# Later places for the weights, sums and turns of gathered rows in the last stage of a graph kernel

## The edit

The places are put into tables by unit. Weights of groups 1 to 6 stand at units 12 to 15 of their own group, with the sum and the turn at 15; those of group 0 at units 4 to 7 of group 1, with the sum at 9 and the turn at 11. Group 7 stays as it was. The end of group 0 stands at units 12 to 15 of group 1, its normalization at unit 0 of group 2, and its store at unit 7 of group 2. The other ends stay.

```diff
     def weights_at(g):
-        return GROUP_UNITS - UNITS_OF if g < 2 else UNITS_OF
+        return GROUP_UNITS + UNITS_OF if g == 0 else UNITS_OF if g == SUPERS - 1 else GROUP_UNITS - UNITS_OF
     def near_at(g):
-        return GROUP_UNITS - 1 if g < 2 else 2 * UNITS_OF + 1
+        return weights_at(g) + (UNITS_OF - 1 if 0 < g < SUPERS - 1 else UNITS_OF + 1)
     def turn_at(g):
-        return GROUP_UNITS - 1 if g < 2 else 3 * UNITS_OF - 1
+        return weights_at(g) + (UNITS_OF - 1 if 0 < g < SUPERS - 1 else 2 * UNITS_OF - 1)
+    def finish_at(g):
+        return GROUP_UNITS + (3 * UNITS_OF if g == 0 else 0)
+    def at_unit(when):
+        return {LAG_UNITS + g * GROUP_UNITS + when(g): g for g in range(SUPERS)}
+    WEIGHT_AT = at_unit(weights_at)
+    NEAR_AT = at_unit(near_at)
+    TURN_AT = at_unit(turn_at)
+    B2_AT = at_unit(lambda g: finish_at(g) if g == 0 else finish_at(g) + 1)
+    TOTAL_AT = at_unit(lambda g: finish_at(g) if g == 0 else finish_at(g) + 3)
+    DENSE_AT = at_unit(lambda g: finish_at(g) + (1 if g == 0 else 2))
+    ROWS_AT = at_unit(lambda g: finish_at(g) + (2 if g == 0 else 5))
+    ROOT_AT = at_unit(lambda g: finish_at(g) + (3 if g == 0 else 6))
+    SCALE_AT = at_unit(lambda g: finish_at(g) + (3 if g == 0 else 7))
+    NORMALIZE_AT = at_unit(lambda g: finish_at(g) + (4 if g == 0 else 8))
...
-                if g >= 2 and k == 2:
+                if g >= 2 and k == (7 if g == 2 else 2):
                     store(g - 2)
                     load_x(g)
...
-                if g >= 1 and k == 6:
-                    norm_root(g - 1, 0, PER)
-                if g >= 0 and weights_at(g) <= k < weights_at(g) + UNITS_OF:
-                    at_n = (k - weights_at(g)) * WEIGHTS
-                    weight(g, at_n, at_n + WEIGHTS)
-                if g >= 1 and k == 8:
-                    normalize(g - 1, 0, PER)
+                if u in ROOT_AT and ROOT_AT[u] > 0:
+                    norm_root(ROOT_AT[u], 0, PER)
+                for i in range(UNITS_OF):
+                    if u - i in WEIGHT_AT:
+                        weight(WEIGHT_AT[u - i], i * WEIGHTS, (i + 1) * WEIGHTS)
+                if u in ROOT_AT and ROOT_AT[u] == 0:
+                    norm_root(0, 0, PER)
+                if u in NORMALIZE_AT:
+                    normalize(NORMALIZE_AT[u], 0, PER)
...
```

More of the change, by code:

```diff
@@ L1145, in _ @@
                     follow(BESIDE + i, UNITS[i * UNITS_OF][1])
[L1146 to L1159, removed]
+                if u in NEAR_AT:
+                    pair_near(NEAR_AT[u])
+                    sum_near(NEAR_AT[u])
+                if u in B2_AT:
+                    add_b2(B2_AT[u])
+                if u in TOTAL_AT:
+                    totals(TOTAL_AT[u], 0, PER)
+                if u in ROWS_AT:
+                    rows_of(ROWS_AT[u], 0, PER)
+                    half_stats(ROWS_AT[u], 0, PER)
+                    row_stats(ROWS_AT[u], 0, PER)
+                if u in SCALE_AT:
+                    norm_scales(SCALE_AT[u], 0, PER)
             add_b2(SUPERS - 1)
@@ L1382, in raw_unit @@
                     still = y2_late[:, (gg - EARLY) * SB:(gg - EARLY + 1) * SB]
-                return unit_pass(u, still, unit_raw[u % RAW_SLOTS], first, k == UNITS_OF - 1 and (q < LAGGED or gg == SUPERS - 1 and turn_at(ii) < GROUP_UNITS - 1),
+                return unit_pass(u, still, unit_raw[u % RAW_SLOTS], first, k == UNITS_OF - 1 and (q < LAGGED or gg == SUPERS - 1 and ii == SUPERS - 1),
                                  chunks)
@@ L1413, in turn @@
                                             ident[:, :], start=False,
-                                            stop=turn_at(g) == GROUP_UNITS - 1 and b % (PER // 2) == PER // 2 - 1)
+                                            stop=g < SUPERS - 1 and b % (PER // 2) == PER // 2 - 1)
                 last.then_inc(s_turn, 1)
@@ L1439, in _ @@
                 g, k = group_unit(u)
[L1440 to L1443, removed]
+                if u in TURN_AT:
+                    turn(TURN_AT[u])
+                if u in DENSE_AT:
+                    dense(DENSE_AT[u], 0, PER)
             for c in range(SB // BANK):
```

## The program it belongs to

```python
def _lap_mul(A, x):
    d = 1.0 / jnp.sqrt(jnp.sum(A, axis=-1))
    return d[:, None] * (A @ (d[:, None] * x))
z = _lap_mul(A, x) @ W1 + b1                    # A: 8192 x 8192, x: 8192 x 128
z = jax.nn.leaky_relu(z, negative_slope=0.1)
sq = jnp.sum(z * z, axis=-1)
d2 = sq[:, None] + sq[None, :] - 2.0 * (z @ z.T)
d2 = jnp.maximum(d2, 0.0)
S = jnp.exp(-jnp.sqrt(d2 + 1e-10) / (2.0 * sigma))
order = jnp.argsort(-S, axis=-1)
ranks = jnp.argsort(order, axis=-1)
S = jnp.where(ranks < k, S, 0.0)                # k = 4, sigma = 1
A2 = S + A
out = _lap_mul(A2, x) @ W2 + b2
x = _layernorm(x + out, axis=-1)
```

## The kernel as it stood

| window, us | length | PE busy us | PE clock | DMA share |
|---|---|---|---|---|
| 2330 to 2370 | 40 | 32.90 | 0.93 | 0.95 |
| 2370 to 2410 | 40 | 40.00 | 0.94 | 0.76 |
| 2450 to 2490 | 40 | 26.94 | 0.79 | 0.64 |
| 2650 to 2690 | 40 | 40.00 | 1.00 | 0.98 |

### Its profile

The page is one execution under the profiler, slowest core; times in us unless marked ns, Lnnn a source line. Parts: engine busy times, 40 slices in busy tenths (PEclk is TensorE's granted clock), DMA queues, the critical chain, the costliest instruction groups (busy, mean ns, idle before and its releaser), DMA issues.

```text
span 2782.6 us, 25191 instructions
## 1 busy us (share of the span) xinstructions
PE 2562.6 (92%) x10010; PEld 1673.2 (60%) x10010; DVE 2281.6 (82%) x1033; ACT 1299.5 (47%) x1625; POOL 950.6 (34%) x759
## 2 busy tenths in 40 slices
PE   0479898999999998899999999999999998989998
PEld 0234343444678886577777777777777755656655
DVE  6878988888677877999999999999999983644544
ACT  0000000000466665577676767676666644545543
POOL 0000000000000000055555555655555538877860
PEclk9989999999999999999999999999999999989999
DMA  9899999998789983034334343434343369879995
GB/s 400 375 410 393 416 381 395 407 397 351 285 312 359 372 341 123 1 106 121 121 114 129 114 129 114 137 113 120 122 128 121 120 250 393 316 299 371 361 365 208
DMA packets 108022, 701.91 MB, mean 252 GB/s; under 512 B 14226, under 2 KB 26562, under 8 KB 66434
## 3 DMA queue, kind: packets, MB, share of 16 engines
q1 hardware_dynamic: 98402, 679.09, 65.1%
q0 software_dynamic: 9504, 21.22, 2.2%
HBM read 691.78 MB, written 8.47 MB: 252 GB/s over the span
## 4 chain that ended last, share of the span: by engine, by line
PE 52%; DVE 6%; POOL 5%; ACT 3%; issue 2%; DMA 1%; ACTq 0%; DVEq 0%; POOLq 0%
PE score_ps L1301 25%; PE prod_ps L1347 11%; PE prod_ps L1253 6%; PE prod_ps L1362 5%; POOL gathered L615 5%; PE score_ps L1294 3%; DVE top_at L990 2%; DVE top L986 2%; ACT gathered L799 1%; DVE unit_lower L1064 1%; ACT unit_upper L787 1%; ACT row_out L811 1%; DVE row_out L1109 0%; DVE gathered L1076 0%; PE score_ps L1424 0%
## 5 line engine op out<-in xcount | busy, mean ns | idle before, releaser
L576 POOL TENSOR_TENSOR lower_quarters<-quarters,upper_piece 128x512 fp32r<-128x512 f32 x464 | 591.5, 1297 | 468.8 <-ACT upper_piece L703 468.8
L1175 PE MATMUL prod_ps<-ring,y 128*128 128x512 f32 x672 | 313.6, 626 | 54.6 <-DMA ring<-adj_tiles 54.6
L615 POOL DMA_INDIRECT gathered<-y_rows,top_at x256 | 325.9, 1273 | 87.0 <-issue 77.7
L1301 PE MATMUL score_ps<-z_h 128*128 128x512 f32 x1024 | 350.2, 423 | 0.0
L745 ACT COPY scores_even<-score_ps 128x1024 f32<-128x1024 f32 x256 | 259.7, 1016 | 193.8 <-PE score_ps L1301 186.1
L745 ACT COPY scores_odd<-score_ps 128x1024 f32<-128x1024 f32 x256 | 259.8, 1016 | 190.2 <-PE score_ps L1301 186.2
L843 DVE TENSOR_TENSOR half_sum<-ring 128x4096 f32<-128x4096 f32 x57 | 252.2, 4425 | 102.1 <-DMA ring<-adj_tiles 102.1
L1301 PE MATMUL score_ps<-z_l,z_h 128*128 128x512 f32 x1024 | 322.2, 396 | 0.0
L1301 PE MATMUL score_ps<-z_h,z_l 128*128 128x512 f32 x1024 | 316.6, 391 | 0.0
L986 DVE MAX8 top<-scores_odd 128x8 f32<-128x8192 f32 x32 | 278.1, 8692 | 26.2 <-ACT scores_odd L745 25.9
L986 DVE MAX8 top<-scores_even 128x8 f32<-128x8192 f32 x32 | 278.2, 8693 | 15.8 <-ACT scores_even L745 14.0
(11 more groups left out here) (141 smaller groups left out, 3831.7 us busy)
## 6 DMA issues: line engine op xcount, KB each, us to landing
ring<-adj_tiles SPq DMA_DIRECT2D x170, 2048.0 KB, 9.7
unit_raw<-adj_tiles SPq DMA_DIRECT2D x140, 1024.0 KB, 7.3
quarters<-adj_tiles SPq DMA_DIRECT2D x232, 512.0 KB, 4.0
park<-adj_tiles SPq DMA_DIRECT2D x14, 2048.0 KB, 9.7
x_y<-x_part SPq DMA_DIRECT2D x12, 512.0 KB, 5.3
y<-x_part SPq DMA_DIRECT2D x8, 512.0 KB, 10.6
work<-d_row POOLq DMA_DIRECT2D x8, 512.0 KB, 8.8
y_rows<-x_y SPq DMA_DIRECT2D x8, 512.0 KB, 5.5
```

The lines of the kernel that those rows point to most:

```text
L576: nc.gpsimd.tensor_tensor(lower_quarters[:, b, at_c], quarters[:, b, at_c], upper_pieces[i % UP][:, :].bitcast(fp32), ALU.subtract).then_i ...
L615: nc.gpsimd.indirect_dma_start(gathered[g % 2][:, k, b * F:(b + 1) * F], None, y2_rows, bass.IndirectOffsetOnAxis(ap=near[:, g * PER + b, ...
L1175: last = nc.tensor.matmul(place(c * BANK), stationary(b), moving(b * SB + c * BANK), start=start and b == 0, stop=stop and b == HALF - 1)
L1301: last = nc.tensor.matmul(score_ps[:, n % 4 * BANK:(n % 4 + 1) * BANK], still[:, t * P:(t + 1) * P], moving[:, n * BANK:(n + 1) * BANK], s ...
```

## Expected

TensorE was taken to set the pace in the last 490 us, with DMA share 0.98 leaving little room. Terms 12.0 + 7.1 + 2.0 + 2 + 3 - 4 - 1 gave 21 us less: 2763 us, range 2754 to 2773.

## Measured

Change in run time: -0.47%.

The changed kernel took 2771.88 us (median of 17 runs, 2766.09 to 2781.80) against 2785.61 us (17 runs, 2779.20 to 2792.44): 13.7 us less, ratio 0.9953, 95% interval 0.9942 to 0.9965. The profiled execution after took 2781.80 us, the slowest of its 17, and its last stage began 5.3 us later than in the profile before (first gather at 2297.3 against 2292.0 us), ahead of all that was changed. From there to the end the stage took 490.6 us before and 482.7 us after.

A forecast was written before the change was run, and what follows sets the result against it.

The forecast's parts named there:

- 7.1 + 2.0 - 4: Group 0's turn: 7.1 us wait and 2.0 us slow turn saved; group 1's turn and next casts 4 us late.
- 12.0 + 2: Group 2: the 12.0 us wait for a cast goes, plus an estimated 2 us of slow running after it.
- Both long waits should go: TensorE's 7.1 us wait at group 0's turn and 12.0 us wait in group 2 vanish with the later weights.
- The 9 us counted for the first group's turn: Group 0's turn: its 7.1 us wait and the 2.0 us by which it ran slowly were counted as saved.
- The last group has little slack: 1 us: Last group, weights still early: little slack against gathers, which may start a few microseconds later from group 2; 1 us lost.
- the later release of the first group's buffer: Group 0's buffer, freed later, delays group 2's gathers; over ten microseconds could give 2795 us; slower had chance 0.04.
- The turn of the second group and the next casts may be late by 4 us: Group 1's last units: group 0's end, weights and sum crowd in, delaying group 1's turn and group 2's casts once.
- 3 us in all: From group 2 on, sums leave the place before lower halves 10 and 11: about 1 us in each of five groups, counted as 3.
- The reserve for a full DMA: Saving from moved sums, about 1 us in each of five groups, counted as only 3 us because DMA was so full.

## Afterwards

### Why the prediction was right in its direction and too high in the gain

Forecast were 2763 us and a gain of 21 us, range 2754 to 2773; measured were 2771.9 us and 13.7 us. The direction held, and the time lies 1 us inside the upper end of the range. That it lies inside is in part luck, for the terms of the sum missed both ways. The profiles give them, each as what TensorE gained or lost against the kernel before. The marks are the starts of the dense layers at the third unit of the third, fourth and last group and the end of the stage: 144.4, 214.6, 435.1 and 490.6 us after the first gather before, 143.8, 196.8, 408.2 and 482.7 us after.

| part of the stage | forecast, us | profiles, us |
|---|---|---|
| first and second group (7.1 + 2.0 - 4) | +5.1 | +0.6 |
| third group, its wait and the slow stretch after it (12.0 + 2) | +14 | +17.2 |
| the four steady groups after it (most of the 3 us for sums) | +3 | +9.1 |
| last group | -1 | -19.0 |
| sum | +21 | +7.9 |

The 17.2 us include the third group's own share of the sums. The two profiled executions differ by 7.9 us in this stage, the medians of all executions by 13.7 us.

**Main cause of the outcome.** The stage cannot end before 256 gathers that GpSimd issues one after another have landed and the last group's work behind them is done. The change took the wait for them out of the third group (12.0 us), and the work ran into the same stream in the last group: 15.8 us of wait. Three kernels wait there: the changed one with eight of the last group's 32 gathers left out, the one with only the first group's steps put back, and the changed one. In them the weights of the last gathers began 414.7, 421.5 and 429.2 us after the first gather was issued, and all ended 53.5 us after that. With the eight gathers left out the changed kernel took 2761.4 us instead of 2771.9; the kernel before with the same cut took 2787.1 us, no less than without it.

**"Both long waits should go" was right, and as a gain it was incomplete.** The 7.1 us wait of the first group's turn and the 12.0 us wait of the third group are both gone. But waits for a stream are not costs to be added up. With the first group's steps moved alone, the kernel took 2787.9 us, no gain: the wait of the third group grew from 12.0 to 15.4 us, and the second group's turn waited 4.7 us. With all but the first group's steps moved it took 2772.4 us, the whole gain. The 9 us counted for the first group's turn (wait and slow turn after it) were worth nothing that could be measured.

**"The last group has little slack: 1 us" is the step that failed.** The place was right, the size was not. At the third unit of the last group TensorE was 26.9 us further on than before, at the end 7.9 us: this group gave back 19.0 us. Of these 15.8 us are the wait itself; the rest followed it, with a mean granted clock of 0.84 from 2730 us to the end, against 0.95 in that window before. The forecast had no term for a longer stream of gathers, only for a start of the third group's gathers a few microseconds later. The stream was 19.3 us longer (422.9 against 403.6 us), and the time that the gathers took beyond 0.944 us each grew by the same 19.3 us (84.2 to 103.5 us). How much that weighs can be estimated from the three kernels above, in which TensorE came to the last group at the same place: with the weights 7.7 and 14.5 us earlier the wait was 8.3 and 13.0 us shorter, so about 1 us less for each. With a stream as long as before, 19.3 us shorter, hardly any of the 15.8 us would have been left, and 1 us would have been about right. That is an estimate; no run had the new order with the old stream. The reason forecast for a delay, the later release of the first group's buffer, did not occur: the third group's first gather followed 0.31 us after the second group's last one, the usual gap.

**"The turn of the second group and the next casts may be late by 4 us" had the wrong reason and half the size.** The turn waited 7.7 us and then took 3.65 us instead of 1.78. The forecast put this down to the first group's end, which now stands there. But the weights of the second group began only when its gathers landed, at 2413.7 us, after ScalarE had stood for 18.55 us. From that landing to the turn it took 13.1 us, as long as from landing to turn in the first group before, where no end of a group stood beside it (2355.96 to 2369.05 us): the first group's end added nothing to this chain. With the subtractions cut to 256 columns and the same order the wait is 1.4 us.

**"3 us in all" for the sums that no longer stand before two lower halves was too low.** A steady group fell from 55.10 to 52.84 us, 2.26 us; over the four groups between the third and the last that is 9.0 us. Only 1.4 us of the 2.26 are waits for lower halves that went. The reserve for a full DMA was not needed: 0.99 was reached in the stretch from 2484.8 to 2695.4 us with TensorE busy throughout. But this gain too could not reach the end past the gathers.

**What stays open.** The profiled run after was its kernel's slowest of 17; its stage is 7.9 us shorter than the one before, where the medians differ by 13.7. In the profile with the first group put back, the stream was 416.6 us, with the same places in the last group. Whether the spread of runs comes from how gathers and subtractions happen to meet was not tested, nor what share of the last group's loss the median execution has.

### What to carry to other kernels

When a wait ends with something that another engine delivers as a stream, moving the consumer only moves the wait: compare the whole stream's length with the whole stage, and look for the last consumer, which has nothing behind it to hide in. A gain is bounded by the end of the stream plus the work that must follow it, here 53.5 us. And check what a faster pace does to the stream itself: the kernel before with each subtraction cut to 256 of 2048 columns, so that most of the lower halves is left out, took 2751.9 us without any change of order, so what VectorE's subtractions cost, by slowing the gathers and by their own length, was more here (33.9 us) than what the places of the steps gave (13.7 us).

### What the runs showed of the hardware beyond what was expected

The issue of an indirect DMA of 128 rows on GpSimd took 0.94 us with 0.30 us between two, and up to 3.03 us when it met a VectorE tensor_tensor with both inputs in SBUF. Over 256 gathers this cost 84 us in the kernel before, 104 us in the changed one, and 8 us in either with each subtraction cut to 256 columns.

Not each meeting lengthens a gather: 37 and 36 of those of normal length also overlapped such an instruction, before and after. The traces tell them apart without exception. All 65 and 71 long gathers started when the tensor_tensor had been running for 0.07 us or more and had over 1 us to go, and each ended 0.81 to 0.90 us after it. None of the 191 and 185 others did: where they met one, it ended at most 0.14 us after the gather's start, or it had not started by 0.05 us before the gather, and they took 0.94 to 0.97 us. An issue that is held thus has about 0.81 us left when it is let go, and 0.94 us without a hold, so it is held about 0.13 us after its start (an estimate from these two numbers). What matters is which of the two starts first: a subtraction that starts in the middle of a gather costs that gather nothing.
